# The fourth tile of x is requested with the first three, and the halving of gamma and beta moves behind block 1 of the weight streams

**Trace summary.** The page is one execution under the profiler, slowest core; times in us unless marked ns, Lnnn a source line. Parts: engine busy times, 40 slices in busy tenths (PEclk is TensorE's granted clock), DMA queues, the critical chain, the costliest instruction groups (busy, mean ns, idle before and its releaser), DMA issues.

```text
span 391.5 us, 10571 instructions; the slowest of 8 cores (386.6 to 391.5 us)
## 1 busy us (share of the span) xinstructions
PE 369.9 (94%) x4014; PEld 286.5 (73%) x4014; DVE 162.2 (41%) x226; ACT 188.8 (48%) x381; POOL 148.3 (38%) x197
## 2 busy tenths in 40 slices
PE   5659999999999899999999999999999999998995
PEld 5448778774766788786788857886688578857885
DVE  2420003104458747770546334480535234725534
ACT  1222553523674565537535474436546642474470
POOL 3951332406274462743042800725033605251412
PEclk9568999999999999999999999999999999999999
DMA  7999999999000640450305012150305200200113
GB/s 165 172 147 165 164 157 219 157 253 296 17 2 2 180 148 2 160 160 5 110 3 197 21 28 84 59 160 1 109 3 161 55 2 15 97 2 2 54 57 109
DMA packets 17217, 38.13 MB, mean 97 GB/s; under 512 B 3322, under 2 KB 5626, under 8 KB 17168
## 3 DMA queue, kind: packets, MB, share of 16 engines
q1 hardware_dynamic: 9600, 26.39, 21.3%
q0 software_dynamic: 7568, 11.06, 19.1%
HBM read 40.12 MB, written 8.39 MB: 124 GB/s over the span
## 4 chain that ended last, share of the span: by engine, by line
PE 83%; DMA 5%; issue 4%; DVE 3%; POOL 2%; ACT 1%; DVEq 0%; POOLq 0%; SPq 0%; ACTq 0%
PE pr L778 45%; PE pr L789 11%; PE pr L648 5%; PE po L711 3%; PE ps L819 3%; DMA COLS<-cols 2%; PE po L847 2%; PE ps L711 2%; DMA WQ<-wq 2%; PE pr L738 2%; PE pr L711 2%; PE pr L861 1%; PE pr L802 1%; PE po L835 1%; POOL RING L946 1%
## 5 line engine op out<-in xcount | busy, mean ns | idle before, releaser
L910 POOL TENSOR_SCALAR VEO<-MVO 128x1 f32<-128x1 f32 x16 | 4.4, 277 | 150.4 <-DVE MVO L445 150.4
L484 DVE TENSOR_TENSOR SAB<-ps,MASKT 128x1024 bf16<-128x1024 f32 x32 | 39.2, 1224 | 49.0 <-PE ps L819 49.0
L637 ACT ACTIVATE UN<-pr,HALF 128x128 bf16<-128x128 bf16 x128 | 46.3, 470 | 16.5 <-PE pr L648 16.5
L778 PE MATMUL pr<-XNT,WK 128*128 128x256 bf16 x448 | 52.6, 273 | 0.0
L778 PE MATMUL pr<-YT,WO 128*128 128x256 bf16 x448 | 51.9, 273 | 0.6 <-DVE SG L523 0.6
L778 PE MATMUL pr<-XNT,WF 128*128 128x256 bf16 x448 | 52.3, 273 | 0.0
L789 PE MATMUL pr<-WV,XNT 128*128 128x512 bf16 x224 | 51.2, 379 | 0.0
L778 PEld LDWEIGHTS pr<-XNT,WF 128*128 128x128 bf16 x448 | 42.4, 98 | 7.7 <-issue 3.0
L778 PEld LDWEIGHTS pr<-YT,WO 128*128 128x128 bf16 x448 | 42.9, 98 | 6.8 <-issue 1.9
L778 PEld LDWEIGHTS pr<-XNT,WK 128*128 128x128 bf16 x448 | 42.7, 98 | 5.4
L778 PE MATMUL pr<-XNT,WQ 128*128 128x256 bf16 x384 | 45.8, 273 | 0.0
(11 more groups left out here) (106 smaller groups left out, 498.1 us busy)
## 6 DMA issues: line engine op xcount, KB each, us to landing
RING<-x SPq DMA_DIRECT2D x16, 512.0 KB, 7.1
RING<-xt SPq DMA_DIRECT2D x16, 512.0 KB, 4.7
y<-RING SPq DMA_DIRECT2D x14, 512.0 KB, 3.8
WQ<-wq POOLq DMA_DIRECT2D x8, 256.0 KB, 9.3
WK<-wk POOLq DMA_DIRECT2D x8, 256.0 KB, 11.5
WF<-wt POOLq DMA_DIRECT2D x8, 256.0 KB, 9.2
WV<-wv POOLq DMA_DIRECT2D x8, 256.0 KB, 11.9
WO<-wo POOLq DMA_DIRECT2D x8, 256.0 KB, 9.9
```

Source lines behind the costliest of these rows:

```text
L484: dve.tensor_tensor(out=SAB[:, w * 1024:(w + 1) * 1024], in0=PS[:], in1=MASKT[:, w * 1024:(w + 1) * 1024], op=ALU.mult).then_inc(s_mk, 1)
L637: ins = act.activation(out=UN[:, f * 128:(f + 1) * 128], in_=bank16(st)[:, f * 128:(f + 1) * 128], func=AF.Identity, bias=HALF[:, 8 + f:9 ...
L778: mm = pe.matmul(bank(st)[:, j * 256:(j + 1) * 256], WS[w][:, k * 1024 + oc * 128:k * 1024 + (oc + 1) * 128], src[:, k * 256:(k + 1) * 256 ...
```

**Starting point.**

| what | value |
|---|---|
| three runs | 394.01, 395.44, 416.96 us (median 395.44) |
| the profiled execution: its own time, its span on the slowest core | 393.11 us, 391.5 us |
| spans of the cores | 386.6 to 391.5 us |
| TensorE matmul busy | 369.9 us (94%) |
| VectorE, ScalarE, GpSimd busy | 162.2, 188.8, 148.3 us |
| TensorE busy in 0 to 10, 10 to 20, 20 to 30, 30 to 40 us | 5.56, 6.80, 5.82, 10.00 us |
| granted TensorE clock in the same stretches | 1.00, 0.55, 0.67, 0.93 |
| mean DMA share in the same stretches, and in 80 to 90 us | 0.73, 0.96, 1.16, 1.09; 1.06 |

**Reference program.**

```python
def _L0_attn_ref(x, Wq, Wk, Wv, Wo, gamma, beta, Wg1, Wg2):
    q = silu(x @ Wq); k = silu(x @ Wk); v = silu(x @ Wv)
    o = lightning_attn(split(q), split(k), split(v), s)   # chunks of 128, state kv decayed per chunk
    o = (o - mean(o)) * rsqrt(var(o) + EPS) * gamma + beta
    gate = sigmoid(x @ Wg1 @ Wg2)
    return o * gate @ Wo

def _L0_ffn_ref(h, W, b, lora_down, lora_up, down_aux, up_aux):
    lilora_weight = up_aux @ (lora_up @ (lora_down @ down_aux))
    return h @ W.T + b + h @ lilora_weight.T

xn = _layernorm(x)
x = x + _L0_attn_ref(xn, ...) * silu(_L0_ffn_ref(xn, ...))
```

**Change tried.** SyncE requests tile 3 of x right behind tiles 0 to 2, without waiting for the first slice of Wq; the request of `COLS` still follows that of tile 3. VectorE's multiply `HALF = 0.5 * COLS[8:24]`, which stood between the normalizing of tile 2 and the statistics of tile 3, now stands behind the FFN weight's stream for block 0, ahead of the statistics of tile 4. GpSimd's part of the step `small` (eight small DMA requests) keeps its place.

```diff
@@ make_steps
     s += [("st", WQ, 0, 0), ("st", WQ, 1, 0), ("xst", 2), ("xn", 2), ("small",), ("xst", 3), ("xn", 3)]
...
     for u in range(4):
         s += [("K", 1, u), ("st", WF, 2 * u, 0), ("st", WF, 2 * u + 1, 0)]
-    s += [("xst", 4), ("xst", 5), ("xn", 4), ("xn", 5)]
+    s += [("half",), ("xst", 4), ("xst", 5), ("xn", 4), ("xn", 5)]
@@ sp_program
             if e[0] == "x":
 
-                if e[1] in (3, 4, 6):
-                    sp.wait_ge(s_w[{3: (WQ, 0), 4: (WF, 4), 6: (WV, 7)}[e[1]]], 16)
+                if e[1] in (4, 6):
+                    sp.wait_ge(s_w[{4: (WF, 4), 6: (WV, 7)}[e[1]]], 16)
@@ dve_program
-            elif kind == "small":
+            elif kind == "half":
                 dve.wait_ge(s_cols, 16)
                 dve.tensor_scalar(out=HALF[:], in0=COLS[:, 8:24], scalar1=0.5, scalar2=None,
                                   op0=ALU.mult).then_inc(s_half, 1)
```

**After the run.** Change in run time: -0.48%.

The changed kernel took 392.22 us (median of 7, 391.44 to 392.99), the kernel before 394.54 us in the same comparison (7 runs); the ratio is 0.9952, 95% interval 0.9934 to 0.9970, so about 1.9 us (1.2 to 2.6) faster.

What follows compares the result with a forecast made beforehand. Opening bound by one chain: Wq's first slice, COLS, tile 3's statistics, TensorE idle. 2.9 us less 1 us, plus half of 2.1 us spared clock, gave about 3 us, cut to 2.7 by the tables: 392.3 us, range 389.0 to 395.8.

Steps and rivals of the forecast that it cites:

- The mechanism: In the opening, COLS leaves the path to tile 3's statistics and tile 3 comes early; GpSimd then ends last.
- the sum: Tile 3's transposes 2.9 us earlier, less 1 us for GpSimd's delay, plus half the slow clock: about 3 us, 2.7 after the limit.
- What ended last afterwards: In the opening, GpSimd's square root for tile 3 stands behind eight small requests ending at 21.31 us; transposes at about 23.5 us.
- The price of the early tile: Tile 3 shares the DMA with Wq's first slices, for which GpSimd waits: 1 us off the gain, an estimate.
- The slow clock: Behind TensorE's idle before tile 3, a shorter idle may spare at most 2.1 us over five groups; half counted.
- The limit by the mask and decay tables: At the first masking, any lead beyond 2.85 us is lost waiting for the tables, leaving about 2.7 us.

**Why the prediction was right, and which terms of it were off.**

The time lay where it was forecast: 392.3 us predicted, 392.22 us measured, faster by less than 2%. The gain was put at about 2.7 us and measured 1.9 us (1.2 to 2.6). The mechanism was right. That the two times agree to 0.1 us is luck: one term of the sum came to nothing, another was too small, and a gain that the sum did not have made up for part of it.

Each tile of x goes through four engines in turn: VectorE takes its statistics, GpSimd works out the square root, VectorE normalizes, TensorE transposes and then multiplies.

**Main cause.** Before the change VectorE could not take the statistics of tile 3 until COLS (the FFN bias, gamma and beta) had landed, for a multiply whose result is read some 80 us later. On the slowest core it waited 5.16 us for that (the 9.54 us that the prediction calls VectorE's wait are the transfer). The landing varied between the cores of the profiled execution, with the multiply at 18.78 to 22.16 us, and the core that got it latest was the slowest. The change takes this wait away. Moving the multiply alone shows it: with tile 3 requested as late as before, the kernel took 390.54 us, ratio 0.9918 (0.9890 to 0.9947). Requesting tile 3 early alone takes the same wait away by another road, since COLS is then requested early too; it took 392.65 us, ratio 0.9944, as the whole change did.

**What ended last afterwards: right.** The prediction said that GpSimd's eight small requests, which stand ahead of the square root for tile 3, would then set its time. They did, on all eight cores: the square root began within 0.03 us of the end of the last request. When four of the eight were put behind it, the transposes of tile 3 came at 23.19 us instead of 25.22 us (means of the cores) and the ratio to the kernel before was 0.9899 (0.9857 to 0.9940).

**The price of the early tile: mis-sized.** Tile 3's 512 KB beside the first slices of Wq were put at 1 us of delay for GpSimd. Measured, the square root of tile 2, which stands behind the requests of Wq, moved from 14.93 to 16.80 us on the mean of the cores, so 1.87 us; with the multiply moved alone it stayed at 14.90 us. Between the slowest cores of the two profiled executions it moved from 15.02 to 16.70 us, 1.68 us. The early request is therefore a cost: the transposes of tile 3 came at 25.22 us on the mean of the cores, and at 23.88 us with the multiply moved alone, whose mean core was also shorter (387.9 against 389.5 us). The request of COLS, 12 KB, moves forward with that of tile 3, and no run here parts the two. The Trainium skill, page "DMA: Bandwidth & Descriptors", section "SWDGE vs HWDGE vs iDMA", says that requests from GpSimd and from SyncE feed different queues inside each DMA engine and that the engine takes turns between them; the delay of 1.87 us agrees with that, though no run here looked at the turns themselves.

**The slow clock: the term that failed.** Behind TensorE's idle ahead of tile 3, five groups of four products took 0.85 us instead of 0.44; the prediction counted half of that as spared, 1 us. Nothing was spared: rows of over 0.9 us behind tile 3 were 30 over the eight cores before and 30 after, and the granted clock on the slowest core was 0.50 there both times (27 to 31 us before, 26 to 30 us after). The idle ahead of them hardly changed (4.07 and 4.04 us on the mean), since TensorE started it earlier by about as much as tile 3 came earlier (25.54 - 4.07 = 21.47 us before, 25.22 - 4.04 = 21.18 us after); why it started earlier is not shown. With four of the eight small requests moved, the idle was 2.20 us and 6 such rows were left, so the term is real, but this change did not reach it.

**The limit by the mask and decay tables: not reached here.** The prediction took a lead beyond 2.85 us to be lost at the first masking of the attention scores, which waits for these tables. The lead was 1.1 us there and the tables were 2.72 us ahead of it. The limit is real, though. With the multiply moved alone, one of the two slowest cores (core 5, 389.1 us) ran into it; its timeline (86 to 92 us) has GpSimd's first use of the tables and the masking start together, both released by the landing:

```profile
88.61 2.12 POOL L927 TENSOR_TENSOR QH<-QT,LAMQB 128x1024 bf16<-128x1024 bf16 x1 [12.05 <-DMA LAMCB<-lamcb]
88.63 1.23 DVE L484 TENSOR_TENSOR SAB<-ps,MASKT 128x1024 bf16<-128x1024 f32 x1 [16.26 <-DMA LAMCB<-lamcb]
```

Another transfer can end a lead as well: with four requests moved, the slowest core waited 2.5 us for the first slice of Wk.

**What the sum left out.** It was built on one core, the slowest of one execution. With the price of the early tile as measured between those two slowest cores, 1.68 us, and nothing from the clock, that sum is 2.9 - 1.68 = 1.2 us. The transposes of tile 3 came 1.23 us earlier on those cores, and the two profiled executions differ by 1.0 us at the end (391.5 and 390.5 us). Over all executions the mean core gained only 0.6 us (390.2 to 389.5 us) while the slowest gained 2.4 us (393.1 to 390.7 us). In the profiled executions the transposes of tile 3 spread from 23.33 to 26.41 us over the cores before and from 25.03 to 25.40 us after: the change replaced a landing that varies by an order of GpSimd that hardly does. The time is the slowest core's, so this is the likely source of what the timed runs gained beyond 1.0 us; it is not shown, since only one execution of each kernel has a trace.

**What to carry to other kernels.**

An operation that nobody reads for a long while belongs behind the work that others wait for, above all if it waits for a transfer itself; look in the timeline for a short operation with a long wait in brackets ahead of a busy chain. When such a wait is taken away, count the next engine's own order, request by request, before expecting the gain, and ask what an earlier transfer delays among those already on their way: here the early request took back on the mean core part of what the moved multiply gained (387.9 us without it, 389.5 us with it). Where the slowest of several cores is the metric, compare the cores of one execution: where a wait differs between them, as here by over 3 us, the shorter one shows what comes behind it.

**What the runs showed of the hardware.**

- The same small transfer, requested at about the same point of the program, let VectorE go on at 18.78 us on one core and at 20.70 to 22.16 us on the seven others of one execution.
- A request of a small transfer by GpSimd held that engine for 0.54 to 1.15 us; the eight of them took 22.96 - 17.62 = 5.34 us of its order in the changed kernel.
- The clock behind an idle of TensorE was not settled by the idle's length alone. In one execution (the multiply moved alone) the products behind an idle of 3.22 us ran at 0.60 us a row of four on one core, and on another core those behind an idle of 2.03 us took 1.06 us a row; the granted clock in 24 to 28 us was 1.00 on the first and 0.57 on the second. In the chain of waits such rows are 0.44 and 0.85 us, at granted clocks of 1.00 and 0.50, the levels of 2.4 and 1.2 GHz.
